# One store and one register load for sorted blocks, four broadcast pieces, and dense routing moved inside the seam of a vision-transformer block

**Profile.** The page is one execution under the profiler, slowest core; times in us unless marked ns, Lnnn a source line. Parts: engine busy times, 40 slices in busy tenths (PEclk is TensorE's granted clock), DMA queues, the critical chain, the costliest instruction groups (busy, mean ns, idle before and its releaser), DMA issues.

```text
span 821.0 us, 18102 instructions
## 1 busy us (share of the span) xinstructions
PE 718.8 (88%) x5542; PEld 435.0 (53%) x5542; DVE 559.6 (68%) x1633; ACT 535.6 (65%) x1654; POOL 421.7 (51%) x474
## 2 busy tenths in 40 slices
PE   6999999999999999999999784796979879897971
PEld 3456565565555656556555462354646546554650
DVE  2566678787787877877888864464757657665762
ACT  1476765766766666665776652484959768795970
POOL 0200101375666665574766765054746656564774
PEclk9999999999999999999999955898989999998995
DMA  9658767566563744535543112968586795858540
GB/s 350 251 212 179 246 154 246 151 215 190 163 241 134 266 174 146 234 137 175 208 147 118 38 44 61 202 147 211 138 213 141 195 220 131 202 142 210 134 107 18
DMA packets 97764, 141.44 MB, mean 172 GB/s; under 512 B 51572, under 2 KB 87541, under 8 KB 93685
## 3 DMA queue, kind: packets, MB, share of 16 engines
q1 hardware_dynamic: 76437, 114.97, 45.6%
q10 hardware_dynamic: 9456, 14.32, 7.6%
q0 software_dynamic: 11776, 11.00, 5.0%
HBM read 123.60 MB, written 18.55 MB: 173 GB/s over the span
## 4 chain that ended last, share of the span: by engine, by line
PE 44%; SPq 20%; DVE 16%; DMA 6%; issue 5%; ACT 5%; POOL 1%; POOLq 0%; DVEq 0%; ACTq 0%
PE psum L471 10%; SPq L373 6%; SPq L407 6%; SPq L406 6%; PE psum L510 6%; PE psum L496 5%; PE psum L607 4%; DMA block_pair<-pair_weights 3%; PE psum L484 3%; DVE nmax L1190 2%; DMA out_sorted<-sorted_result,block_rows 2%; PE psum L539 2%; PE psum L541 2%; ACT probs L764 2%; PE psum L622 2%
## 5 line engine op out<-in xcount | busy, mean ns | idle before, releaser
L1443 POOL DMA_INDIRECT out_sorted<-sorted_result,block_rows x176 | 171.2, 973 | 132.1 <-DVE sorted_result L1331 86.0
L1418 POOL DMA_INDIRECT sorted_rows<-rows_all,row_at x192 | 198.5, 1034 | 60.7 <-issue 58.9
L471 PE MATMUL psum<-xt,tok_w_sb 128*64 128x392 f32 x768 | 154.2, 512 | 6.6 <-DMA xt<-x_in 6.6
L1430 POOL TENSOR_TENSOR h_store<-hidden_hi,hidden_lo 128x394 f32<-128x394 f32 x32 | 32.8, 1025 | 175.7 <-DVE hidden_lo L1290 130.9
L865 ACT ACTIVATE pair_gelu<-psum,block_pair 128x128 f32<-128x128 f32 x352 | 97.7, 374 | 28.6 <-PE psum L682 27.5
L755 ACT ACTIVATE probs<-psum,nmax 99x197 f32<-99x197 f32 x256 | 107.2, 430 | 9.9 <-DVE nmax L1190 9.8
L1190 DVE TENSOR_REDUCE nmax<-psum 99x2 f32<-99x394 f32 x128 | 69.0, 559 | 30.4 <-PE psum L484 29.9
L496 PEld LDWEIGHTS psum<-mats_sb,probs 99*99 99x99 f32 x512 | 54.1, 173 | 56.8 <-ACT probs L764 35.6
L1341 DVE TENSOR_SCALAR normed<-block_rows 128x128 f32<-128x128 f32 x176 | 49.2, 283 | 45.4 <-DMA block_pair<-pair_weights 45.1
L1307 DVE SCALAR_TENSOR_TENSOR weighted<-psum,b_sb,wb 128x394 f32<-128x394 f32 x64 | 40.2, 628 | 57.7 <-PE psum L662 46.4
L496 PE MATMUL psum<-mats_sb,probs 99*99 99x99 f32 x512 | 70.2, 272 | 8.9 <-ACT probs L764 8.2
(11 more groups left out here) (185 smaller groups left out, 1514.1 us busy)
## 6 DMA issues: line engine op xcount, KB each, us to landing
xt<-x_in SPq DMA_DIRECT2D x31, 2352.0 KB, 9.4
block_pair<-pair_weights SPq DMA_DIRECT2D x176, 129.5 KB
wb<-w_rows ACTq DMA_DIRECT2D x16, 788.0 KB, 9.4
block_rows<-sorted_rows SPq DMA_DIRECT2D x176, 34.0 KB
sorted_rows<-rows_all,row_at POOLq DMA_INDIRECT x192
out_sorted<-sorted_result,block_rows POOLq DMA_INDIRECT x176, 2.8
xt<-x_in SPq DMA_DIRECT2D x3, 784.0 KB, 6.3
out_dense<-result ACTq DMA_DIRECT2D x7, 197.0 KB, 6.1
```

The source lines that it names most:

```text
L471: last = nc.tensor.matmul(tok_bank[D * half:D * half + D, 0:2 * PATCHES], tok_w_sb[:, c, :], xt[p][:, c, half, :], start=(c == 0), stop=(c ...
L1418: nc.gpsimd.indirect_dma_start(sorted_rows, bass.IndirectOffsetOnAxis(row_at[:, u // BATCH, r:r + 1], 0), rows_all[:, u, m, :], None).then ...
L1443: nc.gpsimd.indirect_dma_start(out_sorted, bass.IndirectOffsetOnAxis(block_rows[s][:, ID:ID + 1].bitcast(u32), 0), sorted_result[s][:, :], ...
```

**Starting point.**

| | us |
|---|---|
| median of the runs | 821.1 |
| the profiled execution | 822.9 |
| its span | 821.0 |
| PE busy | 718.8 (88%) |
| DVE busy | 559.6 (68%) |
| ACT busy | 535.6 (65%) |
| POOL busy | 421.7 (51%) |

**Computes.**

```
h = concat(cls_tok, patches(x) @ W.T + b)                 # 128 x 197 x 64
n = layernorm(h); q = n @ Wq.T; k = n @ Wk.T
h = h + softmax(q @ k.T / 8) @ n
x2 = layernorm(layernorm(h)) * gamma + beta
logits = x2 @ Wr + br                                     # 8 experts
w = softmax over the two largest logits, 0 elsewhere
h = h + sum_e w[e] * (gelu(x2 @ W1[e] + b1[e]) @ W2[e] + b2[e])
```

**Modification.** The scratch tensors `sorted_rows` and `pair_weights` become regions of one flat DRAM tensor, `store`, the weights behind the rows. A block's place in the weights gets the region's start added in the table (step 13 of `count_blocks`, one instruction with two operations instead of one). `load_blocks` then reads both places of six blocks with one register load of twelve adjacent values. SP also waits for the last weighted sum of attention (`pv_done`) before it loads blocks.

`spread_weights` takes one of four pieces (half of the partitions, four of eight experts). Unit 0's four pieces are issued in round 0, those of unit u + 1 one by one in rounds 8u + 4 to 8u + 7.

In the seam, `choice` can work on some quads of a batch. For dense batch 0 its steps 12 to 14 all come at one place (slot 1 of step t = 31), and `turn_weights(0)` at slot 3 of the same step instead of ahead of step 33. For batch 1, steps 0 to 11 are done for the first three quads in step 32, around the normalisation for the experts, and for the last quad in step 33; counts of `dense_vec` grow by 12.

```diff
@@ sync @@
-                def places(row, max_val):
+                def places(row):
...
-                    for c, at in enumerate(places(pad_at[0:1, c0:c0 + 4], PAIRS * CAP * ROW), c0):
-                        sp.dma_start(rows_at(at), pads[P * c:P * c + P, :]).then_inc(pads_saved, 16)
+                    for c, at in enumerate(places(pad_at[0:1, c0:c0 + 4]), c0):
+                        sp.dma_start(stored(at, ROW), pads[P * c:P * c + P, :]).then_inc(pads_saved, 16)
...
                 def load_blocks(first, end):
-                    pieces = block_places[0:1, 2 * first:2 * end].rearrange("o (b k) -> o b k", k=2)
-                    rows = places(pieces[:, :, 0], (PAIRS * CAP_BLOCKS + PAIRS - 1) * P * ROW)
-                    weights = places(pieces[:, :, 1], PAIRS * P * PAIR_COLS)
-                    for b, row, weight in zip(range(first, end), rows, weights):
+                    values = places(block_places[0:1, 2 * first:2 * end])
+                    for b, row, weight in zip(range(first, end), values[0::2], values[1::2]):
...
-                        sp.dma_start(block_rows[s][:, :], rows_at(row)).then_inc(block_loaded[s], 16)
-                        sp.dma_start(block_pair[s][:, :],
-                                     weights_flat[bass.ds(weight, P * PAIR_COLS)].rearrange("(p h) -> p h", h=PAIR_COLS))\
-                            .then_inc(block_loaded[s], 16)
+                        sp.dma_start(block_rows[s][:, :], stored(row, ROW)).then_inc(block_loaded[s], 16)
+                        sp.dma_start(block_pair[s][:, :], stored(weight, PAIR_COLS)).then_inc(block_loaded[s], 16)
...
                 sp.wait_ge(rows_scattered, 16 * SPARSE * PIECES)
+                sp.wait_ge(pv_done, 2 * NQ)
@@ scalar @@
                     if dense_phase is None:
-                        act.wait_ge(dense_vec, DENSE_VEC * dense_batch + 12)
+                        act.wait_ge(dense_vec, DENSE_VEC * dense_batch + 24)
...
-                def spread_weights(u):
+                def spread_weights(u, piece):
+                    half, e = piece // 2, E // 2 * (piece % 2)
...
-                    for half in range(2):
-                        rows = w_rows[E * half:E * half + E, u, :, :].rearrange("e k n -> e (k n)")
-                        act.dma_start(wb[u % 2][D * half:D * half + D, :, :],
-                                      rows.unsqueeze(0).to_broadcast([D, E, T])).then_inc(wb_loaded[u % 2], 16)
+                    rows = w_rows[E * half + e:E * half + e + E // 2, u, :, :].rearrange("e k n -> e (k n)")
+                    act.dma_start(wb[u % 2][D * half:D * half + D, e:e + E // 2, :],
+                                  rows.unsqueeze(0).to_broadcast([D, E // 2, T])).then_inc(wb_loaded[u % 2], 16)
...
                     if r == 0:
-                        spread_weights(0)
-                    if e == 4 and u + 1 < DENSE:
-                        spread_weights(u + 1)
+                        for piece in range(4):
+                            spread_weights(0, piece)
+                    if e >= 4 and u + 1 < DENSE:
+                        spread_weights(u + 1, e - 4)
@@ vector @@
-                def choice(batch, first_step, end):
+                def choice(batch, first_step, end, quads=range(BATCH), before=0):
+                    rows = slice(PIECES * quads.start, PIECES * quads.stop)
...
                             if dense_phase == 0:
                                 choice(dense_batch, 3 * slot, 3 * slot + 3)
-                            elif slot:
-                                choice(dense_batch, 11 + slot, 12 + slot)
+                            elif slot == 1:
+                                choice(dense_batch, 12, 15)
+                            elif slot == 3:
+                                turn_weights(dense_batch)
...
                     if dense_phase is None:
-                        choice(dense_batch, 0, 12)
+                        choice(dense_batch, 0, 12, LAST_ONES, 12)
                     if ln2 and not att:
+                        choice(DENSE_BATCHES - 1, 0, 6, FIRST_ONES)
                         normed_for_experts()
+                        choice(DENSE_BATCHES - 1, 6, 12, FIRST_ONES)
...
                     if dense_phase is None:
-                        choice(dense_batch, 12, 15)
+                        choice(dense_batch, 12, 15, range(BATCH), 12)
...
-                        dve.wait_ge(wb_loaded[u % 2], 32 * (u // 2) + 32)
+                        dve.wait_ge(wb_loaded[u % 2], 64 * (u // 2) + 64)
...
-                def turn_first_weights():
-                    for batch in range(DENSE_BATCHES - 1):
-                        turn_weights(batch)
...
-                steps(step, {-1: set_up_attention, NQ + 1: turn_first_weights})
+                steps(step, {-1: set_up_attention})
```

More of the change, by code:

```diff
@@ L1124, in _, with wide @@
                 TABLE = ((0, 4), (4, 6), (6, 10), (10, 15))
-                def choice(batch, first_step, end):
-                    own = logits[:, BATCH * batch:BATCH * batch + BATCH, :, :, :].rearrange("p q c a e -> p (q c a) e")
+                def choice(batch, first_step, end, quads=range(BATCH), before=0):
+                    rows = slice(PIECES * quads.start, PIECES * quads.stop)
+                    own = logits[:, BATCH * batch:BATCH * batch + BATCH, :, :, :]\
+                        .rearrange("p q c a e -> p (q c a) e")[:, rows, :]
+                    def wide(column):
+                        return column[:, rows].unsqueeze(2).to_broadcast([C, PIECES * len(quads), E])
@@ L1128, in choice @@
                     for r in range(first_step, end):
                         if r == 0:
-                            dve.wait_ge(logits_ready, SPARSE + BATCH * batch + BATCH)
+                            dve.wait_ge(logits_ready, SPARSE + BATCH * batch + quads.stop)
                         elif r != 12:
-                            dve.wait_ge(dense_vec, DENSE_VEC * batch + r)
+                            dve.wait_ge(dense_vec, DENSE_VEC * batch + before + r)
                         if r == 0:
-                            step = nc.vector.tensor_reduce(top1[:, :], own, axis=AX.X, op=ALU.max)
+                            step = nc.vector.tensor_reduce(top1[:, rows], own, axis=AX.X, op=ALU.max)
@@ L1135, in choice @@
                         elif r == 1:
-                            step = nc.vector.tensor_tensor(is_max[:, :, :], own, wide(top1), ALU.is_equal)
+                            step = nc.vector.tensor_tensor(is_max[:, rows, :], own, wide(top1), ALU.is_equal)
                         elif r == 2:
-                            step = nc.vector.tensor_tensor(ranked[:, :, :], is_max[:, :, :], prio[0:C, :, :], ALU.mult)
+                            step = nc.vector.tensor_tensor(ranked[:, rows, :], is_max[:, rows, :], prio[0:C, rows, :], ALU.mult)
@@ L1139, in choice @@
                         elif r == 3:
[L1140 removed]
+                            step = nc.vector.tensor_reduce(best[:, rows], ranked[:, rows, :], axis=AX.X, op=ALU.max)
                         elif r == 4:
                             wait(dve, router_pool, POOL * batch)
[L1143 removed]
+                            step = nc.vector.tensor_tensor(first[:, rows, :], ranked[:, rows, :], wide(best), ALU.is_equal)
@@ L1144, in choice @@
                         elif r == 5:
-                            step = nc.vector.scalar_tensor_tensor(rest[:, :, :], first[:, :, :], -3.0e38, own,
+                            step = nc.vector.scalar_tensor_tensor(rest[:, rows, :], first[:, rows, :], -3.0e38, own,
                                                                   ALU.mult, ALU.add)
                         elif r == 6:
-                            step = nc.vector.tensor_reduce(top2[:, :], rest[:, :, :], axis=AX.X, op=ALU.max)
+                            step = nc.vector.tensor_reduce(top2[:, rows], rest[:, rows, :], axis=AX.X, op=ALU.max)
@@ L1149, in choice @@
                         elif r == 7:
-                            step = nc.vector.tensor_tensor(is_max[:, :, :], rest[:, :, :], wide(top2), ALU.is_equal)
+                            step = nc.vector.tensor_tensor(is_max[:, rows, :], rest[:, rows, :], wide(top2), ALU.is_equal)
                         elif r == 8:
-                            step = nc.vector.tensor_tensor(ranked[:, :, :], is_max[:, :, :], prio[0:C, :, :], ALU.mult)
+                            step = nc.vector.tensor_tensor(ranked[:, rows, :], is_max[:, rows, :], prio[0:C, rows, :], ALU.mult)
@@ L1153, in choice @@
                         elif r == 9:
-                            step = nc.vector.tensor_reduce(best[:, :], ranked[:, :, :], axis=AX.X, op=ALU.max)
+                            step = nc.vector.tensor_reduce(best[:, rows], ranked[:, rows, :], axis=AX.X, op=ALU.max)
                         elif r == 10:
-                            step = nc.vector.tensor_tensor(second[:, :, :], ranked[:, :, :], wide(best), ALU.is_equal)
```

(7 more changed lines are left out.)

34 lines of the change are left out of this document (18 added, 16 removed).

**Effect.** The edit saved 4.4% of the run time.

The changed kernel takes 784.8 us (median of 4 runs, 781.4 to 788.1) against 821.2 beside it: a ratio of 0.956, interval 0.951 to 0.960, 36 us less. The prediction said 782, range 772 to 804. The profiled execution took 785.2 us, its span is 783.3, 37.7 less than before.

What follows compares the result with a forecast made beforehand. PE bounds a round when fed, but SP's issuing starves it. From 822.9 us profiled: -2 up to round 8, -36.5 in rounds 8 to 63, -1 behind, giving 783.4; median 1.8 lower, said as 782, range 772 to 804.

Steps and rivals of the forecast that it cites:

- The loss and its cause: Rounds 8 to 63: 42.5 us lost because SP takes 1.61 us a block where PE's rounds need one in 1.32.
- The register load: In load_blocks: one load of 12 adjacent values replaces two, taken at 0.94 us; SP needs 230 us instead of 283.
- the first rival: Register load pays by the value, 2.47 us; SP stays at 1.61 us a block: 816 to 821, 819; chance 0.11.
- The pieces: Dense-weight broadcast in four DMAs, one a round: still costs 0.9 us for each of seven broadcasts, 6 us in all.
- a slack of 5 us: Block loads: lead of 7.3 us from issue to normalisation, less 2.2 us the last load needed, leaves about 5 us.
- The seam: Dense routing before the experts' loop: weights turned about 490.4, SP's first block near 502, first broadcast's arrival taken as unchanged.
- The stalls ahead of round 8: Waits before round 8 go with some 7 us more lead; 2 of DVE's 45.1 us counted for them.
- Behind round 63: After the last round: 1 us less, since loads no longer trail while Pool's scatters keep the end where it is.
- Signs named beforehand: Include register loads below 1 us, pair-weight waits under 10 us, steady 3.64 us gelus, SP's first block near 502.
- Rival 2: DMA engines and slots take SP's place in the loop, half of the stalls stay: 798 us; chance 0.15.
- rival 3: Each broadcast's last piece late for the next unit's first expert; decides from 13.7 us, 831 us at 15; chance 0.04.

Runs made afterwards that it cites:

- the two kernels with the old load: Two register loads of six values, two apart, with the broadcast in four pieces, against the kernel before: old seam 816.5 us, new seam 810.5 us.
- 27 slots: 27 block slots instead of 24, on the kernel with new register load, new seam and broadcast in two DMAs in one round: 784.5 us.
- the load alone: Only the joined store and twelve-value register load, broadcast in two DMAs and routing as before, against the kernel before: 803.2 us, ratio 0.976.
- load and seam: Register load and seam as changed, broadcast in two DMAs in one round as before, against the kernel before: 797.8 us, ratio 0.970.
- pieces alone: Broadcast in four pieces and joined store, two register loads of six values and routing as before, against the kernel before: 816.5 us, ratio 0.992.

**Why the prediction came out, point by point.**

**The loss and its cause: right.** 42.5 us were read off as lost between rounds 8 and 63, and a kernel that feeds PE throughout does those rounds in 200.3 us. That SP's pace held the kernel before is shown by the two kernels with the old load, 275.9 us of SP each, what it took before without its waits for slots. But removing it is not enough: with SP fast and the broadcast in a pair 20.2 of the 42.5 us stay. The loss was also not all idle time, as the prediction's comparison with DVE's stalls has it: PE idled 30.3 us of it, and 12.2 are matmuls at a lower granted clock.

**The register load: the right end of the bounds.** Taken at 0.94 us from the four values of pad_at, it took 0.752. By the rule of the Trainium skill ("Runtime: NRT & Kernel Launch", section "Instruction fetch mechanics"), some 200 ns for each register, 12 values would take an estimated 2.4 us and the first rival would have come true; these runs show 0.06 us a register in whole fours, and 0.2 a register where values lie two apart or start off a multiple of four. The measurement decides. SP's own total was forecast at 230 us and is 250 less 28.7 of waits, 221.

**The pieces: their price right, their worth left out.** The prediction priced what the broadcast would still cost (6 us) and left open what the time would be without them. Rounds 8 to 63 lost 205.5 - 200.2 = 5.3 us, close to the 6. The comparison of a backlog (6.7 us for a pair, 1.7 for pieces) with a slack of 5 us had the mechanism, and the runs with pairs and with 27 slots show it: pairs beyond the slack cost 12 us, 4 us more slack takes them back. What I misjudged was how far a pair overruns: the load alone was expected at 788 to 800 and took 803.2. The backlog beyond the slack, 1.7 us for each of seven pairs, counts idle time only; with load and seam PE idled 15.4 us in rounds 8 to 63, and the granted clock cost 5.7 more. And the 241 GB/s taken as a limit are the rate of one mix of transfers: from 604 to 606 us before it was 314.

**The two edits need each other.** Load alone 19.5 us, pieces alone 6, both 35. The first removes the shortage, the second the late loads that show once it is gone.

**The seam: 2 us forecast, 1.1 measured at round 8.** Each move came within 2 us of its forecast (weights turned at 490.2, SP's first block at 500.1, gap 2.3 us earlier), and the arrival of the first broadcast within its bounds, but on their later side: 0.7 us later than before. The reason given, that it shares the DMA engines with early block loads, is not what the runs show: a pair lands in 11.1 to 11.8 us with them and without, and the pieces, for which the prediction set no price here, in 12.1 to 14.2. That the total came close to the forecast is in part luck. The stalls ahead of round 8, counted as 2 us, were 3.6 and are gone. What the seam is worth in the end is not settled: 6.0 us between the medians where SP is the bound (816.5 to 810.5), and with SP fast 5.4 with pairs (803.2 to 797.8) and 2.6 with pieces (787.4 to 784.8), where in both cases the intervals overlap.

**Behind round 63: wrong by sign, 1.5 us.** Instead of 1 us less it is 0.5 us more. Loads no longer trail, but Pool scatters the last blocks back to back, the last at 775.00, and had 25 of them to do behind the gelu of round 63 instead of 24: that stretch was Pool's, before and after.

**Signs named beforehand.** DVE's wait for pair weights came to 14.0 us where I named under 10, in 20 small waits; SP's waits for slots, the 30 loads under 1 us and the DMA share over four rounds came as named, SP's first block 2 us before its 502, and the gelus at 3.74 us a round on the mean (205.5 / 55), not a steady 3.64. Rival 2, half of the stalls staying for slots and landings, is what the load without the pieces does (797.8 with the seam, 798 named); rival 3 never showed: no weighing but the first stood for a broadcast in the changed kernel. Its 44.5 us for all that is won are 5 more than the sum's 39.5, with which rival 3 would decide from 12.9 us instead of 13.7.

**What to carry to other kernels.**

Compare the pace of each issuing queue with the pace of the engine that should bound the loop, per item: 1.61 against 1.32 us told the loss of 42.5 us here, though SP is never counted as busy. Once the queue is fast, ask what caps the lead of its loads (here the slots) and what burst may eat it; spreading the burst and adding slots were worth the same 12 to 13 us, and with both, the burst spread over twice the rounds, the loop reaches PE's own pace. Values that a queue loads into registers should lie side by side, in whole fours that start at a multiple of four. And when a median stands alone, look at its minimum and maximum: 468/840/1323 was two prices in turn.

**What the runs showed that I had not expected.**

A register load of six adjacent values takes 0.72 or 1.28 us, by where it starts, and one of two (0.468) is dearer than one of four (0.298). A broadcast in four pieces is better for the loads beside it and worse for its own first reader: unit 0's lands 12.1 to 14.2 us after its first issue instead of 11.1 to 11.8. And a stall costs PE more than its length: behind the one shown the granted clock was 0.50 for some 6 us.
